# Contextual attention on Trainium2: neighbour partitions by DMA instead of by shuffles, with the folds two tiles behind

## The edit

SyncE sends each finished `stage` tile but the last through two DMA transfers of 127 partitions each, shifted by one partition up and by one down, to two pairs of buffers: the two shuffle buffers for even tiles, and `sq` (whose content is no longer needed) with a new buffer for odd ones. `fold_columns` waits for the transfers and does the two multiply-adds; the last tile keeps its shuffles. The folds run two tiles behind the scores instead of one, both ahead of `finish`, and on ScalarE the exponentials of a tile come ahead of the copies of the tile before it.

```diff
--- before.py
+++ after.py
@@ -114,7 +114,7 @@
                   "out_stored", "outputs_ready", "outputs_turned", "margins", "parts_ready", "projected", "projection_added",
                   "result_kept", "result_out", "result_turned", "root_ready",
                   "second_done", "spread", "squares_read", "squares_ready", "squares_summed", "sums_inverted", "sums_out", "sums_stored", "sums_packed", "inverse_stored", "inverse_in",
-                  "turned", "variance_ready", "weighted_out", "zeroed"):
+                  "turned", "neighbours_in0", "neighbours_in1", "variance_ready", "weighted_out", "zeroed"):
             sem(n)
 
         t_d = nc.dram_tensor("t_scratch", [NIMG, P, TOK], f32, kind="Internal").ap()
@@ -655,6 +655,9 @@
         stage = [sbt(f"stage{i}", [P, ROWS, LT, PAD]) for i in range(2)]
         shuf = [sbt(f"shuf{i}", [P, PAD * PAD]) for i in range(2)]
         C = [sbt(f"C{i}", [P, PAD, LT, LOW]) for i in range(2)]
+        extra = sbt("shuf2", [P, LT * ROWS * PAD])
+        width = LT * ROWS * PAD
+        neighbours = [[s[:, 0:width] for s in shuf], [sq[:].rearrange("p r c -> p (r c)")[:, 0:width], extra[:]]]
         nextq = [s[:, 0:(PAD - 1) * LOW].rearrange("p (r c) -> p r c", c=LOW) for s in shuf]
         xs = C[1][:].rearrange("p r a c -> p (r a c)")[:, 0:4 * (LT + 1) * P].rearrange("p (a i n) -> p a i n", a=2, i=2)
 
@@ -679,12 +682,26 @@
             return 1, n - 4 * LT, LT
 
         with nc.Block() as block:
+            @block.sync
+            def _(sp):
+                for pt in range(LT - 1):
+                    sp.wait_ge(sem("turned_out"), pt + 1)
+                    if pt >= 2:
+                        sp.wait_ge(sem("columns_folded"), 2 * (pt - 1))
+                    flat = stage[pt % 2][:].rearrange("p r a c -> p (r a c)")
+                    into = neighbours[pt % 2]
+                    sp.dma_start(into[0][1:P], flat[0:P - 1]).then_inc(sem(f"neighbours_in{pt % 2}"), 16)
+                    sp.dma_start(into[1][0:P - 1], flat[1:P]).then_inc(sem(f"neighbours_in{pt % 2}"), 16)
+                sp.wait_ge(sem("neighbours_in0"), 16 * LT)
+                sp.wait_ge(sem("neighbours_in1"), 16 * (LT - 2))
+
             @block.gpsimd
             def _(pool):
                 for i in range(2):
                     nc.gpsimd.memset(stage[i][:], 0.0)
                 for i in range(2):
                     nc.gpsimd.memset(XT[0:P, 1, i, LT, :], 0.0)
+                nc.gpsimd.memset(extra[:], 0.0)
                 nc.gpsimd.memset(gsm[:, 3:4], 0.0).then_inc(sem("consts"), 1)
                 pool.wait_ge(sem("source_kept"), (NX + 3) // 4)
                 for i in range(2):
@@ -724,17 +741,21 @@
                         dve.wait_ge(sem("exps_turned"), pt - 1)
                     nc.vector.tensor_scalar(diag[pt % 2][:], ident[:], rz[:, pt:pt + 1], None, ALU.mult).then_inc(sem("diag_ready"), 1)
 
-                def fold_columns(pt, i):
-
-                    dve.wait_ge(sem("turned_out"), pt + 1)
-                    s = stage[pt % 2]
-                    flat = s[:].rearrange("p r a c -> p (r a c)")
-                    lanes = [min(max(j + 2 * i - 1, 0), LOW - 1) for j in range(LOW)]
-                    chain(nc.vector.stream_shuffle(shuf[i][:, 0:LT * ROWS * PAD], flat, lanes))
-                    sh = shuf[i][:, 0:LT * ROWS * PAD].rearrange("p (r a c) -> p r a c", r=ROWS, c=PAD)
-                    keep = (left, right)[i]
-                    nc.vector.scalar_tensor_tensor(C[i][:, 1 + pt:2 + pt + LT * (ROWS - 1):LT, :, :], sh[:, :, :, 2 * i:2 * i + LOW],
-                                                   keep[:], s[:, :, :, 1:1 + LOW], ALU.mult, ALU.add).then_inc(sem("columns_folded"), 1)
+                def fold_columns(pt):
+
+                    if pt < LT - 1:
+                        dve.wait_ge(sem(f"neighbours_in{pt % 2}"), 2 * 16 * (pt // 2 + 1))
+                    else:
+                        dve.wait_ge(sem("turned_out"), pt + 1)
+                    for i in range(2):
+                        if pt == LT - 1:
+                            lanes = [min(max(j + 2 * i - 1, 0), LOW - 1) for j in range(LOW)]
+                            flat = stage[pt % 2][:].rearrange("p r a c -> p (r a c)")
+                            chain(nc.vector.stream_shuffle(neighbours[pt % 2][i], flat, lanes))
+                        sh = neighbours[pt % 2][i].rearrange("p (r a c) -> p r a c", r=ROWS, c=PAD)
+                        nc.vector.scalar_tensor_tensor(C[i][:, 1 + pt:2 + pt + LT * (ROWS - 1):LT, :, :], sh[:, :, :, 2 * i:2 * i + LOW],
+                                                       (left, right)[i][:], stage[pt % 2][:, :, :, 1:1 + LOW],
+                                                       ALU.mult, ALU.add).then_inc(sem("columns_folded"), 1)
 
                 for pt in range(LT):
                     dve.wait_ge(sem("scores_ready"), pt + 1)
@@ -745,13 +766,11 @@
                                                          in1=wgt[:], scale=1.0, scalar=-3.0e38, op0=ALU.mult, op1=ALU.max,
                                                          accum_out=nmx[:, pt:pt + 1]))
                     nc.vector.tensor_scalar(nmx[:, pt:pt + 1], nmx[:, pt:pt + 1], -1.0, None, ALU.mult).then_inc(sem("scores_scaled"), 1)
-                    if pt >= 1:
-                        fold_columns(pt - 1, 0)
+                    if pt >= 2:
+                        fold_columns(pt - 2)
                     finish(pt)
-                    if pt >= 1:
-                        fold_columns(pt - 1, 1)
-                fold_columns(LT - 1, 0)
-                fold_columns(LT - 1, 1)
+                fold_columns(LT - 2)
+                fold_columns(LT - 1)
 
                 dve.wait_ge(sem("columns_folded"), 2 * LT)
                 dve.wait_ge(sem("consts"), 3)
@@ -894,6 +913,9 @@
                 for pt in range(LT + 1):
                     if 1 <= pt < LT - 1:
                         keep(pt)
+                    if pt < LT:
+                        act.wait_ge(sem("scores_scaled"), pt + 1)
+                        nc.scalar.activation(e[pt % 2][:], e[pt % 2][:], ACT.Exp, bias=nmx[:, pt:pt + 1], accum_out=zs[:, pt:pt + 1]).then_inc(sem("exp_done"), 1)
                     if pt >= 1:
                         q = pt - 1
                         act.wait_ge(sem("exps_turned"), q + 1)
@@ -904,9 +926,6 @@
                             turned = ps[:, k + lt // 4, (lt % 4) * P:(lt % 4 + 1) * P].rearrange("p (r c) -> p r c", c=LOW)
                             ins = nc.scalar.activation(stage[q % 2][:, :, lt, 1:1 + LOW], turned, ACT.Copy, scale=mmT[:, lt:lt + 1])
                         ins.then_inc(sem("turned_out"), 1)
-                    if pt < LT:
-                        act.wait_ge(sem("scores_scaled"), pt + 1)
-                        nc.scalar.activation(e[pt % 2][:], e[pt % 2][:], ACT.Exp, bias=nmx[:, pt:pt + 1], accum_out=zs[:, pt:pt + 1]).then_inc(sem("exp_done"), 1)
 
                 act.wait_ge(sem("columns_folded"), 2 * LT)
                 act.wait_ge(sem("consts"), 3)
```

## The program it belongs to

```python
Xd = X[:, :, ::DIL, ::DIL]                        # 32 x 32 positions, L = 1024
scores = jnp.einsum('bpcuv,blcuv->blp', Xp, Wn).reshape(B, L, h, w)
yi = scores * mm
yi = jax.nn.softmax(yi * SCALE, axis=1) * mm
T = jnp.einsum('blij,blcuv->bcijuv', yi, deconv_W)
canvas = canvas.at[:, :, r[:, None, :, None], c[None, :, None, :]].add(T)
return canvas[:, :, 1:1 + H, 1:1 + W] / 4.0
...
x = x + _L0_conv_ref(_gn(x), L0_conv_mask)        # layer 0, contextual stage
t = t + _L1_attn_ref(_ln_t(t), ...)               # layer 1, self-attention
t = t + _L1_ffn_ref(_ln_t(t), ...)                # layer 1, experts
```

## The kernel as it stood

| | |
|---|---|
| median of 3 runs | 3457.76 us (3451.18 to 3460.31) |
| the profiled execution | 3460.29 us, its span 3458.4 us |
| TensorE busy | 3079.4 us, 89% of the span |
| VectorE busy | 2646.2 us, 77% |
| ScalarE busy | 2450.7 us, 71% |
| GpSimd busy | 206.1 us, 6% |
| mean granted TensorE clock | 0.943 of full speed |

### One profiled run, no edit

One profiled execution on the slowest core, in us unless ns is written; L12 is line 12 of the kernel. 1 busy time (PEld: TensorE's weight loads), 2 busy tenths in 40 slices (PEclk: granted clock), 3 DMA queues, 4 the chain that ended last, 5 costly groups with the idle time before them and its releaser, 6 DMA issues. The chain is left out here.

```text
span 3458.4 us, 61046 instructions
## 1 busy us (share of the span) xinstructions
PE 3079.4 (89%) x25919; PEld 1415.9 (41%) x25919; DVE 2646.2 (77%) x2609; ACT 2450.7 (71%) x3030; POOL 206.1 (6%) x291
## 2 busy tenths in 40 slices
PE   4889999996978999998778999999598999999678
PEld 3744333333744333333664333333484433333254
DVE  4657899898456999988574899899665788999823
ACT  3319999995416999996533999998541899999520
POOL 1000000000000000000000000000000000000000
PEclk9999999997998999999799999999698899999879
DMA  0003454452001444544000444454100244444389
GB/s 28 1 1 74 102 113 103 100 110 73 2 0 37 102 102 106 111 96 109 14 1 1 98 105 102 102 109 97 62 1 1 61 102 102 105 102 105 86 286 361
DMA packets 61424, 291.56 MB, mean 84 GB/s; under 512 B 14976, under 2 KB 15392, under 8 KB 34000
## 3 DMA queue, kind: packets, MB, share of 16 engines
q0 software_dynamic: 32000, 218.12, 27.9%
q1 hardware_dynamic: 27984, 60.97, 5.2%
q10 hardware_dynamic: 1152, 8.39, 0.6%
HBM read 64.69 MB, written 21.43 MB: 25 GB/s over the span
## 5 line engine op out<-in xcount | busy, mean ns | idle before, releaser
L1290 DVE TENSOR_TENSOR S<-S,ring 128x2048 f32<-128x2048 f32 x768 | 1760.2, 2292 | 143.9 <-ACT ring L1270 75.2
L1270 ACT ACTIVATE ring<-ps 128x1536 f32<-128x1536 f32 x1024 | 1486.2, 1451 | 0.0
L1187 PE MATMUL ps<-ring,V 128*32 128x512 f32 x8192 | 1083.5, 606 | 1.1 <-ACT ring L1270 1.1
L1264 ACT ACTIVATE ring<-ps 128x512 f32<-128x512 f32 x1024 | 614.5, 600 | 55.5 <-PE ps L1176 32.6
L1176 PEld LDWEIGHTS ps<-qhi,khi 32*128 32x128 f32 x4096 | 197.1, 182 | 913.3 <-ACT ring L1264 851.3
L1176 PE MATMUL ps<-qhi,khi 32*128 32x512 f32 x4096 | 521.6, 498 | 49.8 <-ACT ring L1264 42.1
L1176 PE MATMUL ps<-qlo,khi 32*128 32x512 f32 x4096 | 416.8, 394 | 0.0
L1176 PE MATMUL ps<-qhi,klo 32*128 32x512 f32 x4096 | 415.0, 394 | 0.0
L1187 PEld LDWEIGHTS ps<-ring,V 128*32 128x32 f32 x8192 | 167.7, 108 | 393.8 <-issue 365.2
L853 PE MATMUL ps<-C,XT 128*128 128x512 f32 x512 | 220.8, 593 | 5.8 <-DVE C L768 5.8
L1161 POOL DMA_DIRECT2D M<-ring x160 | 135.1, 844 | 1464.1 <-ACT ring L1270 1428.4
(11 more groups left out here) (252 smaller groups left out, 2520.9 us busy)
## 6 DMA issues: line engine op xcount, KB each, us to landing
M<-ring POOLq DMA_DIRECT2D x192, 1024.0 KB, 7.0
W<-in_L_ffn_weight_dram POOLq DMA_DIRECT2D x16, 1024.0 KB, 10.4
W<-in_L_ffn_weight_dram SPq DMA_DIRECT2D x16, 1024.0 KB, 15.2
X<-in_x_dram SPq DMA_DIRECT2D x20, 512.0 KB, 5.1
t_scratch<-X SPq DMA_DIRECT2D x4, 2048.0 KB, 6.3
inverse_over_qlo<-zi_scratch SPq DMA_DIRECT2D x112, 64.0 KB, 2.0
tin<-t_scratch SPq DMA_DIRECT2D x3, 2048.0 KB, 12.3
out_dram<-tin ACTq DMA_DIRECT2D x6, 1024.0 KB, 6.0
```

The source lines that it names most:

```text
L1187: last = nc.tensor.matmul(ps[h * D:(h + 1) * D, 7, :], V[:, kt, h * D:(h + 1) * D], PR[:, t % PBUFS, h * BANK:(h + 1) * BANK], start=(kt = ...
L1264: nc.scalar.activation(PR[:, t % PBUFS, 0:BANK], ps[:, 0, :], ACT.Exp, scale=SCALE1).then_inc(sem("exp_done"), 1)
L1270: nc.scalar.activation(PR[:, t % PBUFS, BANK:H * BANK], ps[:, s:s + 3, :].rearrange("p a n -> p (a n)"), ACT.Exp, scale=SCALE1).then_inc(s ...
L1290: nc.vector.tensor_tensor(dst, dst, PR[:, t % PBUFS, :], ALU.add).then_inc(sem("tile_added"), 1)
```

## On the chip

Slower: a run takes 27.6% more time than it did.

| | before | after |
|---|---|---|
| median | 3455.94 us (3451.18 to 3460.31, 4 runs) | 4413.40 us (4408.88 to 4418.51, 4 runs) |
| span of the profiled execution | 3458.4 us | 4416.1 us |
| TensorE busy | 3079.4 us (89%) | 3120.1 us (71%) |
| VectorE busy | 2646.2 us (77%) | 2567.6 us (58%) |
| mean granted TensorE clock | 0.943 | 0.848 |

The ratio is 1.2764 with a 95% interval of 1.2735 to 1.2794: the kernel became 957 us slower. The busy time of VectorE did fall, by 78.6 us. It was paid for with waits.

What follows compares the result with a forecast made beforehand. The prediction took one DMA engine's queue to bound each image: seven 43 us pairs from near 914 end at 1215, folds add 8, 1223 against 982.3; 241 us an image, 963 in all, 4421 us, raised to 4440, range 4300 to 4700.

Steps and rivals of the forecast that it cites:

- What bounds the stage: First pass over the eight tiles: TensorE binds at first, busy 58.69 of 60 us; VectorE only in the last 27 us.
- The time of a pair: Two shifted 127-row transfers per tile, 1.11 MB, on one DMA engine at 25.7 GB/s: 43 us.
- the queue never runs empty: In each image, every pair is issued during the one before; seven pairs from near 914 end at 1215 us.
- both transfers share the engine: Both 127-row transfers of a tile's pair queue on the same DMA engine, so a pair takes 43 us.
- The total: Whole kernel: 241 us more an image, 963 in all, gives 4421 us; raised to 4440, range 4300 to 4700.
- that allowance: Whole kernel: a slower engine or landing gaps add some more, raising 4421 us to 4440.
- The gain with quick neighbours: Late tiles, rows dealt over engines: last transposes 4 us earlier, half taken back, 3448 us; chance of faster 0.10.
- the landing of the neighbours: A tile's pair of shifted transfers, if dealt over all engines, lands in 4.6 us or little more.

## Looking back

### Why the prediction was right, and which terms it mis-sized

**The main cause.** The kernel became 957 us slower (ratio 1.276) because each new transfer has 127 rows and therefore runs on one of the 16 DMA engines. The trace shows the cause and its price: while the folds wait, a share of 0.06 of the DMA engines is busy at 26 GB/s, a pair of transfers of 1.11 MB lands every 42.3 us on average (six pairs from 1197.06 to 1451.13 us are 254.1 us), and VectorE waits for them 28 times for 1066.1 us in all. With each transfer cut into 112 and 15 rows, same bytes and same shift, the kernel took 3457.85 us, against 3460.29 of the kernel before. With a cut into 124 and 3 rows four engines worked (share 0.25, 91 GB/s) and it took 3567.02 us. The order of folds and exponentials alone, with the shuffles kept, changed nothing (ratio 1.0005).

The Trainium skill, "DMA: Bandwidth & Descriptors", section "Why a DMA increments its semaphore by 16 and not by 1", says that the number of engines is the largest one up to 16 that divides the counts of the slowest dimension on both sides, and gives 127 partitions as an example that gets one. These runs agree: share 0.06 for 127 rows, 0.25 for 124.

**What bounds the stage.** The prediction said that TensorE binds the first tiles and VectorE the last ones. Both held. With transfers dealt out and fourteen of sixteen shuffles gone, the first five of the eight sets of transposes of each image ran at the same times as before (the fifth 41.2 us behind the first, in both kernels), so VectorE's work was not what they waited for. In the late tiles, with all shuffles kept and only the order changed, VectorE was busy for 39.22 of 43 us and TensorE for 27.96.

**The time of a pair.** The prediction gave one engine 25.7 GB/s and a pair 43 us. Measured were 26 GB/s and 42.3 us a pair.

**That the queue never runs empty, and that both transfers share the engine.** Both held. From 1154 to 1451 us the DMA share was 0.06 and the rate 26 GB/s, which is one engine without a pause, and each pair was sent while the one before it was under way. From the first transposes to the last fold of the second image the time grew from 74.9 to 312.9 us, by 237.9 us; the prediction had 241. Over the four images it is 951.8 us against a forecast of 963.

**The total.** Forecast were 4440 us, of which 19 us were allowed for gaps and a slower engine. 4413.4 us were measured. Neither gaps nor a slower engine showed, so that allowance was wrong, and the sum without it, 4421 us, is closer.

**The gain with quick neighbours.** Here a step missed. The prediction said that if the rows were dealt out, the last transposes would come 4 us earlier, the late transfers would take back about half of it, and with 2 to 3 us gained an image the kernel would take 3448 us. With each transfer cut into 112 and 15 rows it took 3457.85 us against 3460.29. The last transposes came 1.0 us earlier in the second image, 0.2 in the third, and 1.5 and 0.5 us later in the first and the last (counted from the first transposes). From first transposes to last fold the four images took 301.5 us against 299.6: no gain, but a loss of 2 us in all. With all shuffles kept and only the order of the change they took 296.5 us, so dealt-out transfers cost this stage 5 us more than the fourteen shuffles an image that they replace. The mis-sized term is the landing of the neighbours, taken as 4.6 us from one large copy. The fold started 6.4 us after the copy to the staged tile had ended, since the last of the four issues begins 2.5 us after that copy and its transfer then takes about 4 us to land. In the late tiles of the second image VectorE waited 3.12, 2.42 and 4.45 us for it in place of the 2.7 us of shuffles. Whether a pair sent with fewer issues would bring the expected gain was not tried.

### What to carry to other kernels

Before a transfer is put on the path of a loop, look at the number of rows of its slowest dimension: a shift by one partition turns 128 rows into 127, and costs all engines but one. Cutting the odd rows off into a transfer of their own brings the engines back, and the profile shows it in the DMA share of a window no longer than the transfer (1/16 for one engine). Then ask what the engine that is relieved will wait for instead: in tiles of 7.5 us, two shuffles of 1.4 us are no dearer than a transfer that arrives 6.4 us after its source is ready.

### What the runs showed of the hardware

- The issue itself can stand for as long as a transfer: with transfers of 127 rows queued on one engine, the issues on SyncE took 19.60 and 21.10 us, against 0.71 us for the first one of the image, when nothing was under way. Whether an engine that also computes would lose that time if it sent them was not tried.
- The issue of a transfer of 15 rows behind two of 112 took 1.2 to 1.4 us in the second image, more than twice that of the large ones (0.55 and 0.60 us). With 3 rows behind two of 124 it took 1.35 to 1.96 us there. The cause is open.
- One busy engine moved less the more of them worked on these shifted copies: 26 GB/s alone (127 rows), 22.5 GB/s each of four (share 0.25, 90 GB/s, 124 and 3 rows), and 17.8 GB/s each with nearly all at work (share 0.91, 259 GB/s, 112 and 15 rows). Before the change a stretch with a share of 0.96 moved 394 GB/s, 25.7 GB/s each, so it is not the number of engines alone. The cause is open.
- After a wait of 31 us the sixteen transposes took 3.52 us instead of 1.95; the granted clock of that stretch was 0.62, where it was 1.00 in the tiles before the change (the levels are 1.2 and 2.4 GHz).
